# Leaky ReLU and row maximum of the attention scores in one VectorE operation a head

## The chip, the core and the metric

The kernel runs on one core of a Trainium2 chip. Its five engines work from queues of their own: TensorE (PE in the profile, with its weight loads as PEld), VectorE (DVE), ScalarE (ACT), GpSimd (POOL) and SyncE (SP), which only issues DMAs here. They meet through semaphores: an instruction waits until a counter has reached a value, and another one raises it when it ends. The metric is the device time of one execution in microseconds (us).

## The reference

64 graphs of 128 nodes with 256 features each. Two graph attention layers (4 heads of 128, then 1 head of 256) inside a residual, then a graph convolution inside another:

```python
e = leaky_relu(asrc[:, :, None, :] + adst[:, None, :, :], 0.2)   # z -> max(z, 0.2 z)
e = where(mask[..., None], e, -1e9)                              # mask: an edge, or the diagonal
attn = softmax(e, axis=1)
out = einsum("bsdh,bshf->bdhf", attn, xl)                        # heads side by side, or their mean

h = maximum(layernorm(x), 0)
x = x + gat(elu(gat(h, W1, ...)), W2, ...)
h = maximum(layernorm(x), 0)
x = x + h + einsum("bni,doi->bno", h, weights) + take(bias, adj).sum(2)
```

The part that matters here is the softmax of a leaky ReLU: for each target node and head, the maximum of 128 scores, then the exponential of score minus maximum, then the sum.

## The kernel before

Every array of one graph has 128 rows, one for a partition. The work of a graph is cut into some 60 stages, and each engine runs its own list of stages, in `pipeline(engine, [(stage, lag), ...])`: in turn t the engine goes down its list and runs each stage for graph t minus its lag. So the order on an engine is written out by hand, one turn is one graph's worth of work on every engine, and stages of about a dozen different graphs stand in one turn. The middle turns are a hardware loop of 4 turns a round. Stages whose `p` is even or odd only (the loads, `aggregate1`, `largest_labels`, `inverse_std1`, `mask_off_diagonal`) work on two graphs at once, so turns alternate between two kinds. Nothing is scheduled by a program: the semaphores and the lists decide.

The path of the scores of layer 1 (`scores1`, lag 0): TensorE writes z for all four heads, 128 x 512, into the PSUM bank `pZ` (L895, L898); ScalarE's `scaled1` writes 0.2 z into the SBUF tile `L1` (L441); VectorE's `leaky1` makes the maximum of `pZ` and `L1` into `L1` (L729); VectorE's `max1` reduces `L1` to one negated maximum a head in `nmax1` (L734); ScalarE's `exp1` makes the four exponentials with their sums (L446); VectorE's `recip1` (L738) and GpSimd's `normalise1` (L345) make P; TensorE transposes it (L906), and so on. `pZ` is a single bank: `scores1` of the next graph waits for `s_L1`, the end of `leaky1`.

Layer 2 does the same with one head, 128 x 128, in the bank `pC`: `scaled2` (L474), `leaky2` (L765, lag 3, near the end of VectorE's list), `max2` (L769, lag 4, near its head, so directly behind `leaky2` in time), `exp2` (L478), `recip2` (L773), and `normalise2` on VectorE (L779).

Other VectorE stages that will be spoken of: `layer_norm1` (L704), which makes `hn` from `x_all` for TensorE's transpose L867; `elu_max` (L744), the ELU of layer 1, taken below as the mark at which a turn of VectorE begins; `aggregate2` (L794), the mean and variance `mv2` for which GpSimd's `inverse_std2` (L337, L339) waits. GpSimd's list in the order of a turn: L375, L352, L337, L339, then either L321 and L323 or L368, then L359, L345 (`normalise1`) and L329 (`split_h1`, the low part of `h1`).

The place of `leaky1`, `max1` and their neighbours in VectorE's list is this:

```python
(elu_max, 2), (normalise2, 4), (low_rows1, -1), (layer_norm1, -2), (release1, -4), (leaky1, 0),
(aggregate1, -4), (residual2, 7), (max1, 0), (residual1, 4), ...
```

Of the kernel before, what the change touches and what calls it, by code (L numbers as in the profile page):

```python
# [5 lines left out]
def gat_graphconv_block(  # L6
# [47 lines left out]
    def pipeline(eng, steps):  # L54

        lags = [lag for _, lag in steps]
        lo = -(-(max(lags) + 4) // TURN) * TURN
        hi = (G + min(lags)) // TURN * TURN

        def slot(t, place):  # L60
            for stage, lag in steps:
                g = t - lag
                if not isinstance(g, int) or 0 <= g < G:
                    stage(g, (place - lag) % TURN)

# [18 lines left out]
    with ExitStack() as ctx:  # L84
        def sb(name, shape, dt=F32):
            return ctx.enter_context(nc.sbuf_tensor(name, shape, dt))
# [4 lines left out]
        def sem(name):  # L91
            return ctx.enter_context(nc.semaphore(name))
# [84 lines left out]
        L1 = two("L1", [128, H, 128])  # L177
        nmax1 = two("nmax1", [128, H])
# [12 lines left out]
        L2 = two("L2", [128, 128])  # L191
        nmax2 = two("nmax2", [128, 1])
# [20 lines left out]
        pZ = pb("pZ", [128, 512])  # L213
# [3 lines left out]
        pC = 2 * [pb(f"pC{p}", [128, 512]) for p in range(2)]  # L217
# [5 lines left out]
        s_ident, s_consts, s_prep, s_w3T, s_w3ready, s_w1ready, s_w2ready = (  # L223
            sem(n) for n in ("ident", "consts", "prep", "w3T", "w3ready", "w1ready", "w2ready"))
# [5 lines left out]
        s_n0, s_mask, s_xb = sem("n0_done"), sem("mask_done"), sem("x_biased")  # L230
        s_T0, s_hThi, s_hTlo = sem("T0"), sem("hThi"), sem("hTlo")
        s_xl1, s_lo1, s_xlsb = sem("xl1"), sem("rows1_low"), sem("xl_sb")
        s_R1, s_rows1, s_z1, s_sc1, s_L1, s_max1, s_exp1, s_rsum1, s_P1 = (
            sem(n) for n in ("R1", "rows1_sb", "z1", "scaled1", "leaky1", "max1", "exp1", "rsum1_done", "P1_done"))
        s_PT, s_PT1, s_attn1, s_E, s_elu_a, s_h1, s_h1hi, s_h1lo = (
            sem(n) for n in ("PT", "PT1_sb", "attn1", "elu_exp", "elu_a", "h1_done", "h1hi", "h1lo"))
        s_xl2, s_ab2hi, s_n0col, s_ab2, s_xl2sb = sem("xl2"), sem("ab2hi"), sem("n0col"), sem("ab2_done"), sem("xl2_sb")
        s_R2, s_rows2, s_z2, s_sc2, s_L2, s_max2, s_exp2, s_rsum2, s_P2 = (
            sem(n) for n in ("R2", "rows2_sb", "z2", "scaled2", "leaky2", "max2", "exp2", "rsum2_done", "P2_done"))
        s_P2T, s_PT2, s_attn2, s_x2, s_bn2, s_mv2, s_rs2a, s_rs2, s_h2n = (  # L240
            sem(n) for n in ("P2T", "PT2_sb", "attn2", "x2", "bn2_done", "mv2_done", "rs2a", "rs2", "h2n_done"))
        s_T2, s_h2hi, s_h2lo, s_fin, s_out, s_stored = (
# [151 lines left out]
        def _(act):  # L394
# [39 lines left out]
                    act.wait_ge(s_z1, g - 1)  # L434
                act.activation(lhs1[p][0:ROWS1, :], pH[0:ROWS1, 0:128], ACT.Copy).then_inc(s_rows1, 1)

            def scaled1(g, p):
                act.wait_ge(s_z1, g + 1)
                if after(g, 2):
                    act.wait_ge(s_P1, g - 1)  # L440
                act.activation(L1[p][:, :, :].rearrange("p h s -> p (h s)"), pZ[:, :], ACT.Copy, scale=SLOPE).then_inc(s_sc1, 1)  # L441

            def exp1(g, p):
                act.wait_ge(s_max1, g + 1)
                for h in range(H):
# [21 lines left out]
                    act.wait_ge(s_fin, g - 3)  # L467
                act.activation(lhs2[p][0:ROWS, :], pC[p][0:ROWS, 0:128], ACT.Copy).then_inc(s_rows2, 1)

            def scaled2(g, p):  # L470
                act.wait_ge(s_z2, g + 1)
                if after(g, 2):
                    act.wait_ge(s_P2, g - 1)
                act.activation(L2[p][:, :], pC[p][:, 0:128], ACT.Copy, scale=SLOPE).then_inc(s_sc2, 1)  # L474

            def exp2(g, p):
                act.wait_ge(s_max2, g + 1)
                act.activation(L2[p][:, :], L2[p][:, :], ACT.Exp, bias=nmax2[p][:, :],  # L478
                               accum_out=sum2[p][:, :]).then_inc(s_exp2, 1)

            def copy_PT2(g, p):
# [39 lines left out]
            def high_w2(g, p):  # L521
                if not first(g):
# [1 line left out]
                act.wait_ge(s_w2dma, 64)  # L524
                act.activation(w2_hi[:, :, 0:D], w2_f[:, :, :], ACT.Copy).then_inc(s_w2hi, 1)

            pipeline(act, [(scaled2, 4), (exp1, 1), (exp2, 4), (high_w1, -3), (high_w2, 0), (elu_exp, 2), (score_rows2, 3), (copy_b1, -1),
                           (score_rows1, -1), (scaled1, 0), (high_h1, 2), (no_edges, -5), (copy_PT2, 4), (relu_h2, 5),
                           (features2, 3), (copy_PT1, 1), (relu_h, -2), (place_label_rows, 3)])

        @block.vector
        def _(dve):
# [68 lines left out]
            def weigh_w2_dst(g, p):  # L601
# [123 lines left out]
                dve.tensor_tensor(xl[p][:, :], pX[:, :], b1_bc[:, :], ALU.add).then_inc(s_xlsb, 1)  # L725

            def leaky1(g, p):
                dve.wait_ge(s_sc1, g + 1)
                dve.tensor_tensor(L1[p][:, :, :].rearrange("p h s -> p (h s)"), pZ[:, :],  # L729
                                  L1[p][:, :, :].rearrange("p h s -> p (h s)"), ALU.max).then_inc(s_L1, 1)  # L730

            def max1(g, p):
                dve.wait_ge(s_L1, g + 1)
                dve.tensor_reduce(nmax1[p][:, :], L1[p][:, :, :], AX.X, ALU.max, negate=True).then_inc(s_max1, 1)  # L734

            def recip1(g, p):
                dve.wait_ge(s_exp1, g + 1)
# [20 lines left out]
            def low_scores2(g, p):  # L758
                dve.wait_ge(s_ab2hi, g + 1)
                dve.tensor_tensor(ab2[p][:, 3:LO + 4:LO], pY[:, D:C2], ab2[p][:, 2:LO + 3:LO].bitcast(F32),  # L760
                                  ALU.subtract).then_inc(s_ab2, 1)

            def leaky2(g, p):
                dve.wait_ge(s_sc2, g + 1)
                dve.tensor_tensor(L2[p][:, :], pC[p][:, 0:128], L2[p][:, :], ALU.max).then_inc(s_L2, 1)  # L765

            def max2(g, p):
                dve.wait_ge(s_L2, g + 1)
                dve.tensor_reduce(nmax2[p][:, :], L2[p][:, :], AX.X, ALU.max, negate=True).then_inc(s_max2, 1)  # L769
# [26 lines left out]
            def residual2(g, p):  # L796
# [1 line left out]
                dve.wait_ge(s_h2n, g + 1)  # L798
                dve.tensor_tensor(of_graph(x_all, g, D), pF[:, 0:D], of_graph(x_all, g, D), ALU.add).then_inc(s_out, 1)

            pipeline(dve, [(weigh_w2_dst, 0), (max2, 4), (high_scores2, 3), (zero_counts, 3), (take_off_excess, 2), (low_scores2, 3),
                           (weigh_w1_src, -2), (features1, 1), (layer_norm2, 5), (sum_w3, 1), (recip2, 4), (recip1, 1),
                           (elu_max, 2), (normalise2, 4), (low_rows1, -1), (layer_norm1, -2), (release1, -4), (leaky1, 0),
                           (aggregate1, -4), (residual2, 7), (max1, 0), (residual1, 4), (weigh_w1_dst, -2),
                           (largest_labels, 3), (split_w3, 3), (weigh_w2_src, -2), (stats2, 4), (release2, 4),
                           (label_terms, 2), (stats1, -5), (aggregate2, 4), (leaky2, 3), (largest_of_rows, 3),
                           (largest_label, 6)])
# [22 lines left out]
        def _(pe):  # L830
# [174 lines left out]
```

## Time and profile before

| | |
|---|---|
| time, median of 3 runs | 523.26 us (522.91 to 523.29) |
| time of the profiled execution | 523.36 us |
| its span, first to last instruction | 521.6 us |
| busy PE / PEld / DVE / ACT / POOL | 488.1 / 420.0 / 487.1 / 444.9 / 386.5 us |
| the same as share of the span | 94 / 81 / 93 / 85 / 74 % |
| mean granted TensorE clock | 0.993 of full speed |
| mean DMA traffic | 45 GB/s |

"Busy" is the share of the span in which an engine had an instruction under way. Instructions overlap on an engine: the next one starts a little before the one in front has ended. So a step (start to next start) is a better price than a duration, and both are read below. A row of a group gives the line, the engine, the operation, output <- inputs, the shapes, the count, the busy time, the mean duration in ns, and the idle time in front with what ended it.

### The profile page before, as it was taken

How to read it: one execution, taken by the hardware profiler on the slowest of the kernel's cores; microseconds unless marked ns; L12 is line 12 of the kernel's file. 1: busy time of each engine (PE TensorE's matmuls, PEld its weight loads, DVE VectorE, ACT ScalarE, POOL GpSimd, SP SyncE). 2: the span in 40 equal slices, each digit the busy share in tenths (PEclk: the TensorE clock that was granted, in tenths of full speed). 3: DMA queues.
4: the chain of work that ended last, by engine and by line, in shares of the span. 5: the costliest groups of instructions: out<-in, count | busy, mean ns of one | idle time of the engine just before them, and what ended most of it. 6: DMA issues, size and time to landing. Idle time of an engine off the chain costs nothing.

```text
span 521.6 us, 14585 instructions
## 1 busy us (share of the span) xinstructions
PE 488.1 (94%) x3428; PEld 420.0 (81%) x3428; DVE 487.1 (93%) x1437; ACT 444.9 (85%) x1604; POOL 386.5 (74%) x556
## 2 busy tenths in 40 slices
PE   4498999999999999999999999999999999999875
PEld 1377788888888888888888888888888888888764
DVE  7989999999999999999999999999999999999763
ACT  2378999989999999999999999999999999998841
POOL 3276878878787788887777788878777887877642
PEclk9999999999999999999999999999999999999997
DMA  8110101111110111111101111111011111000011
GB/s 237 37 32 8 33 27 53 54 34 53 51 48 24 51 51 51 46 36 51 51 23 49 51 51 51 31 51 51 23 49 51 51 51 33 20 24 21 23 42 41
DMA packets 29148, 23.72 MB, mean 45 GB/s; under 512 B 1976, under 2 KB 28860, under 8 KB 29120
## 3 DMA queue, kind: packets, MB, share of 16 engines
q1 hardware_dynamic: 27328, 21.44, 13.4%
q10 hardware_dynamic: 1792, 1.98, 1.4%
q8 instruction: 9, 0.15, 0.1%
q14 instruction: 19, 0.16, 0.1%
HBM read 14.56 MB, written 8.39 MB: 44 GB/s over the span
## 4 chain that ended last, share of the span: by engine, by line
PE 47%; DVE 23%; issue 16%; POOL 6%; ACT 5%; ACTq 1%; DVEq 1%; POOLq 0%
DVE hn L704 8%; PE pA L913 6%; PE pY L925 4%; PE pY L926 4%; PE pY L927 4%; PE pA L906 3%; POOL P L345 3%; ACT L L441 3%; DVE nmax L734 3%; DVE L L729 3%; PE pC L950 3%; PE pH L867 2%; PE pZ L898 2%; PE pF L969 2%; PE pZ L895 2%
## 5 line engine op out<-in xcount | busy, mean ns | idle before, releaser
L446 ACT ACTIVATE L<-L,nmax 128x128 f32<-128x128 f32 x256 | 100.1, 406 | 8.8 <-DVE nmax L734 8.8
L329 POOL TENSOR_TENSOR h_lo<-h,h_hi 128x512 fp32r<-128x512 f32 x64 | 83.0, 1297 | 17.3 <-ACT h_hi L500 17.3
L352 POOL TENSOR_TENSOR hT_lo<-hT_f,hT_hi 128x256 fp32r<-128x256 f32 x64 | 47.3, 739 | 42.8 <-ACT hT_hi L429 42.6
L925 PE MATMUL pY<-w_hi,h_hi 128*128 128x258 f32 x256 | 76.5, 299 | 0.9 <-POOL h_lo L329 0.6
L926 PE MATMUL pY<-w_lo,h_hi 128*128 128x258 f32 x256 | 72.6, 283 | 0.0
L927 PE MATMUL pY<-w_hi,h_lo 128*128 128x258 f32 x256 | 72.5, 283 | 0.0
L345 POOL TENSOR_TENSOR P<-L,rsum 128x512 f32<-128x512 f32 x64 | 66.5, 1039 | 6.3 <-DVE rsum L738 6.3
L913 PE MATMUL pA<-PT,xl 128*128 128x128 f32 x512 | 67.6, 275 | 0.5 <-ACT PT L454 0.5
L704 DVE TENSOR_SCALAR hn<-x_all,mv,rstd 128x256 f32 (+1 forms) x64 | 64.5, 1007 | 2.1
L913 PEld LDWEIGHTS pA<-PT,xl 128*128 128x128 f32 x512 | 62.9, 192 | 0.7 <-ACT PT L454 0.7
L446 ACT ACTIVATION_READ_ACCUMULATOR L<-L,nmax 128x1 f32 x256 | 52.2, 204 | 0.0
L886 PE MATMUL pX<-w_hi,hT_hi 128*128 128x512 f32 x128 | 50.9, 398 | 0.3 <-DVE xl L725 0.3
L887 PE MATMUL pX<-w_lo,hT_hi 128*128 128x512 f32 x128 | 51.0, 399 | 0.0
L888 PE MATMUL pX<-w_hi,hT_lo 128*128 128x512 f32 x128 | 51.0, 398 | 0.0
L359 POOL TENSOR_TENSOR h2T_lo<-h2T_f,h2T_hi 128x256 fp32r<-128x256 f32 x64 | 48.9, 763 | 1.7 <-ACT h2T_hi L494 1.7
L925 PEld LDWEIGHTS pY<-w_hi,h_hi 128*128 128x128 f32 x256 | 48.3, 189 | 1.6 <-POOL h_lo L329 0.9
L926 PEld LDWEIGHTS pY<-w_lo,h_hi 128*128 128x128 f32 x256 | 48.8, 190 | 0.0
L927 PEld LDWEIGHTS pY<-w_hi,h_lo 128*128 128x128 f32 x256 | 48.5, 190 | 0.0
L375 POOL TENSOR_TENSOR x_all<-x_all,b_bc 128x256 f32 (+1 forms) x64 | 48.1, 752 | 0.0
L441 ACT ACTIVATE L<-pZ 128x512 f32<-128x512 f32 x64 | 38.2, 597 | 9.5 <-PE pZ L898 9.3
L337 POOL TENSOR_TENSOR ve<-mv,eps_col 128x1 f32<-128x1 f32 x64 | 12.1, 190 | 45.6 <-DVE mv L794 44.6
L462 ACT ACTIVATE elu_e<-pA,minus_ones 128x512 f32<-128x512 f32 x64 | 43.6, 682 | 1.9 <-PE pA L913 1.9
(156 smaller groups left out, 1735.7 us busy)
## 6 DMA issues: line engine op xcount, KB each, us to landing
x_all<-in_x SPq DMA_DIRECT2D x32, 256.0 KB, 2.8
out<-x_all SPq DMA_DIRECT2D x32, 256.0 KB, 2.2
adj_all<-in_adj SPq DMA_DIRECT2D x32, 128.0 KB, 2.6
x_all<-in_L_gnn_W ACTq DMA_DIRECT2D x2, 512.0 KB, 5.4
rhs<-lhs SPq DMA_DIRECT2D x64, 6.0 KB
rhs<-lhs SPq DMA_DIRECT2D x64, 1.0 KB
x_all<-in_L_gnn_weights ACTq DMA_DIRECT2D x2, 256.0 KB, 7.7
x_all<-in_L_gnn_att_src ACTq DMA_DIRECT2D x1, 128.0 KB, 6.1
```

Of the source, the lines that this page charges most:

```text
L329: pool.tensor_tensor(h1_lo[p][:, :, :].rearrange("p a b -> p (a b)"), h1[p][:, :], h1_hi[p][:, :, :].rearrange("p a b -> p (a b)").bitcast ...
L345: pool.tensor_tensor(P1[p][:, :, :], L1[p][:, :, :], rsum1[p][:, :].unsqueeze(2).broadcast_to([128, H, 128]), ALU.mult).then_inc(s_P1, 1)
L441: act.activation(L1[p][:, :, :].rearrange("p h s -> p (h s)"), pZ[:, :], ACT.Copy, scale=SLOPE).then_inc(s_sc1, 1)
L446: last = act.activation(L1[p][:, h, :], L1[p][:, h, :], ACT.Exp, bias=nmax1[p][:, h:h + 1], accum_out=sum1[p][:, h:h + 1])
L704: dve.tensor_scalar(hn[p][:, :], of_graph(x_all, g, D), mv1[:, p, 0:1], rstd1[:, p:p + 1], ALU.subtract, ALU.mult).then_inc(s_hn, 1)
L886: pe.matmul(pX[:, :], hT_hi[p][:, k, :], w1_hi[:, k, :], start=(k == 0), stop=False)
L887: pe.matmul(pX[:, :], hT_hi[p][:, k, :], w1_lo[:, k, :], start=False, stop=False)
L888: mm = pe.matmul(pX[:, :], hT_lo[p][:, k, :], w1_hi[:, k, :], start=False, stop=(k == KD - 1))
L913: mm = pe.matmul(pA[:, h * 128:(h + 1) * 128], xl[p][:, h * FH:(h + 1) * FH], PT1[p][:, h, :], start=True, stop=True)
L925: pe.matmul(pY[:, 0:C2], h1_hi[p][:, k, :], w2_hi[:, k, :], start=(k == 0), stop=False)
L926: pe.matmul(pY[:, 0:C2], h1_hi[p][:, k, :], w2_lo[:, k, :], start=False, stop=False)
L927: mm = pe.matmul(pY[:, 0:C2], h1_lo[p][:, k, :], w2_hi[:, k, :], start=False, stop=(k == KH - 1))
```

## The change

`max(z, 0.2 z)` is written as `0.2 (z + relu(4 z))`: for positive z that is 0.2 x 5 z, for negative z 0.2 z. The ScalarE stages `scaled1` and `scaled2` become `extra1` and `extra2` and write `relu(4 z)` instead of `0.2 z`, in the same place and shape. On VectorE, `leaky1` becomes one `tensor_tensor_reduce` for each head: it writes `-0.2 (z + relu(4 z))` over the tile and the minimum over the row into that head's column of `nmax1`. The tile now holds the scores with their sign turned, and its minimum is what the negated maximum was; `exp1` and `exp2` take `scale=-1.0`. `max1` and `max2` are gone. `scores1` waits for `s_max1` where it waited for `s_L1`. Both leaky stages have a wait on `s_ident` more, a counter that is complete early in the kernel. `release1`, which only waits, now stands in front of `layer_norm1`.

```diff
-            def scaled1(g, p):
+            def extra1(g, p):
...
-                act.activation(L1[p][:, :, :].rearrange("p h s -> p (h s)"), pZ[:, :], ACT.Copy, scale=SLOPE).then_inc(s_sc1, 1)
+                act.activation(L1[p][:, :, :].rearrange("p h s -> p (h s)"), pZ[:, :], ACT.Relu, scale=EXTRA).then_inc(s_sc1, 1)
...
-                    last = act.activation(L1[p][:, h, :], L1[p][:, h, :], ACT.Exp, bias=nmax1[p][:, h:h + 1],
+                    last = act.activation(L1[p][:, h, :], L1[p][:, h, :], ACT.Exp, bias=nmax1[p][:, h:h + 1], scale=-1.0,
...
             def leaky1(g, p):
+
+                dve.wait_ge(s_ident, 6)
                 dve.wait_ge(s_sc1, g + 1)
-                dve.tensor_tensor(L1[p][:, :, :].rearrange("p h s -> p (h s)"), pZ[:, :],
-                                  L1[p][:, :, :].rearrange("p h s -> p (h s)"), ALU.max).then_inc(s_L1, 1)
-
-            def max1(g, p):
-                dve.wait_ge(s_L1, g + 1)
-                dve.tensor_reduce(nmax1[p][:, :], L1[p][:, :, :], AX.X, ALU.max, negate=True).then_inc(s_max1, 1)
+                for h in range(H):
+                    last = dve.tensor_tensor_reduce(L1[p][:, h, :], pZ[:, h * 128:(h + 1) * 128], L1[p][:, h, :], -SLOPE, HUGE,
+                                                    ALU.add, ALU.min, nmax1[p][:, h:h + 1])
+                last.then_inc(s_max1, 1)
...
             def leaky2(g, p):
+                dve.wait_ge(s_ident, 6)
                 dve.wait_ge(s_sc2, g + 1)
-                dve.tensor_tensor(L2[p][:, :], pC[p][:, 0:128], L2[p][:, :], ALU.max).then_inc(s_L2, 1)
-
-            def max2(g, p):
-                dve.wait_ge(s_L2, g + 1)
-                dve.tensor_reduce(nmax2[p][:, :], L2[p][:, :], AX.X, ALU.max, negate=True).then_inc(s_max2, 1)
+                dve.tensor_tensor_reduce(L2[p][:, :], pC[p][:, 0:128], L2[p][:, :], -SLOPE, HUGE,
+                                         ALU.add, ALU.min, nmax2[p][:, :]).then_inc(s_max2, 1)
...
-            pipeline(dve, [(weigh_w2_dst, 0), (max2, 4), (high_scores2, 3), (zero_counts, 3), (take_off_excess, 2), (low_scores2, 3),
+            pipeline(dve, [(weigh_w2_dst, 0), (high_scores2, 3), (zero_counts, 3), (take_off_excess, 2), (low_scores2, 3),
...
-                           (elu_max, 2), (normalise2, 4), (low_rows1, -1), (layer_norm1, -2), (release1, -4), (leaky1, 0),
-                           (aggregate1, -4), (residual2, 7), (max1, 0), (residual1, 4), (weigh_w1_dst, -2),
+                           (elu_max, 2), (normalise2, 4), (low_rows1, -1), (release1, -4), (layer_norm1, -2), (leaky1, 0),
+                           (aggregate1, -4), (residual2, 7), (residual1, 4), (weigh_w1_dst, -2),
...
-                    pe.wait_ge(s_L1, g)
+                    pe.wait_ge(s_max1, g)
```

How the instructions stand on VectorE in the middle of the loop, before, from `normalise2` of a turn to its statistics (hn is the layer norm's output, L and nmax the scores and the negated maxima):

```order
L779 TENSOR_SCALAR P<-L,rsum 128x128 [waits P2T,rsum2_done]
L716 TENSOR_TENSOR lhs<-pH,lhs 32x128 [waits rows1_sb]
L704 TENSOR_SCALAR hn<-x_all,mv,rstd 128x256 [waits T0,rs1]
L729 TENSOR_TENSOR L<-pZ,L 128x512 [waits scaled1]
L734 TENSOR_REDUCE nmax<-L 128x4 [waits leaky1]
L784 TENSOR_TENSOR x_all<-pC,x_all 128x256 [waits x_biased,attn2]
```

The same place in the changed kernel (the lines have moved by 1 to 3; the pair of L735 stands there four times, one pair a head):

```order
L780 TENSOR_SCALAR P<-L,rsum 128x128 [waits P2T,rsum2_done]
L719 TENSOR_TENSOR lhs<-pH,lhs 32x128 [waits rows1_sb]
L707 TENSOR_SCALAR hn<-x_all,mv,rstd 128x256 [waits T0,rs1]
L735 ISA L,nmax<-pZ,L 128x128 [waits extra1,ident]
L735 ISA nmax 128x1
...
L785 TENSOR_TENSOR x_all<-pC,x_all 128x256 [waits x_biased,attn2]
```

Two instructions of 512 columns have become eight: each head has an operation over 128 columns and one that writes out one column, the accumulator's. In the turns that have `aggregate1` and `residual2` between `leaky1` and `max1`, the eight stand in front of those two.

The end of VectorE's turn on the scores of layer 2, before:

```order
L794 BN_AGGR mv<-bn 128x2 [waits bn2_done,ident]
L765 TENSOR_TENSOR L<-pC,L 128x128 [waits scaled2]
L769 TENSOR_REDUCE nmax<-L 128x1 [waits leaky2]
L750 CAST ab<-pY 128x2 [waits R2,xl2]
L756 CAST ab<-n_all 128x2 [waits R2,n0_done]
```

and in the changed kernel:

```order
L795 BN_AGGR mv<-bn 128x2 [waits bn2_done,ident]
L769 ISA L,nmax<-pC,L 128x128 [waits extra2,ident]
L769 ISA nmax 128x1
L753 CAST ab<-pY 128x2 [waits R2,xl2]
L759 CAST ab<-n_all 128x2 [waits R2,n0_done]
```

The number of instructions is the same here, two, and the second no longer waits for the first through a semaphore. A turn has 6 VectorE instructions more in all.

## Rows read from the trace of the kernel before

**Rows 1.** Stretch, length; busy us of PE, PEld, DVE, ACT, POOL; clock, DMA, GB/s.
```profile
100.00:380.00 280.00, 276.63 (x1999) 241.16 (x1998) 273.38 (x810) 259.03 (x942) 224.32 (x320) 1.00 0.15 46
```

**Rows 2.** Waits in 100 to 380 us: waiter, awaited: us, times, longest.
```profile
DVE xl L725 <- issue: 0.3, 1, 0.3
...
PEld pH L867 <- DVE hn L704: 8.9, 19, 0.5
PEld pH L958 <- issue: 3.8, 21, 0.2
PEld pC L935 <- issue: 3.1, 10, 0.4
PEld pA L906 <- POOL P L345: 3.0, 9, 0.3
```

**Rows 3.** VectorE, timeline, end of a turn and a long turn; start, duration.
```profile
202.15 0.17 DVE L794 BATCH_NORM_AGGREGATE mv<-bn 128x2 f32<-128x6 f32 x1
202.23 0.26 DVE L765 TENSOR_TENSOR L<-pC,L 128x128 f32<-128x128 f32 x1
202.53 0.29 DVE L769 TENSOR_REDUCE nmax<-L 128x1 f32<-128x128 f32 x1
202.73 0.15 DVE L750 CAST ab<-pY 128x2 fp32r<-128x2 f32 x1
...
204.11 0.16 DVE L738 RECIPROCAL rsum<-sum 128x4 f32<-128x4 f32 x1
204.18 0.66 DVE L744 SCALAR_TENSOR_TENSOR h<-elu_e,pA 128x512 f32<-128x512 f32 x1
204.75 1.04 DVE L779 TENSOR_SCALAR P<-L,rsum 128x128 f32<-128x128 f32 x1
...
206.14 1.35 DVE L704 TENSOR_SCALAR hn<-x_all,mv,rstd 128x256 f32 x1
```

**Rows 4.** VectorE, timeline, the short turn behind it.
```profile
212.22 0.66 DVE L744 SCALAR_TENSOR_TENSOR h<-elu_e,pA 128x512 f32<-128x512 f32 x1
212.79 0.36 DVE L779 TENSOR_SCALAR P<-L,rsum 128x128 f32<-128x128 f32 x1
...
213.50 0.72 DVE L704 TENSOR_SCALAR hn<-x_all,mv,rstd 128x256 f32 x1
214.14 0.68 DVE L729 TENSOR_TENSOR L<-pZ,L 128x512 f32<-128x512 f32 x1
214.74 0.41 DVE L799 TENSOR_TENSOR x_all<-pF,x_all 128x256 f32 x1
215.07 0.67 DVE L734 TENSOR_REDUCE nmax<-L 128x4 f32<-128x512 f32 x1
215.66 0.41 DVE L784 TENSOR_TENSOR x_all<-pC,x_all 128x256 f32 x1
...
218.91 0.65 DVE L744 SCALAR_TENSOR_TENSOR h<-elu_e,pA 128x512 f32<-128x512 f32 x1
```

**Rows 5.** GpSimd, timeline, beside those two turns.
```profile
203.90 0.81 POOL L359 TENSOR_TENSOR h2T_lo<-h2T_f,h2T_hi 128x256 fp32r<-128x256 f32 x1
204.67 1.04 POOL L345 TENSOR_TENSOR P<-L,rsum 128x512 f32<-128x512 f32 x1
206.06 1.27 POOL L329 TENSOR_TENSOR h_lo<-h,h_hi 128x512 fp32r<-128x512 f32 x1 [0.36 <-ACT h_hi L500]
...
212.33 0.74 POOL L359 TENSOR_TENSOR h2T_lo<-h2T_f,h2T_hi 128x256 fp32r<-128x256 f32 x1
213.03 1.04 POOL L345 TENSOR_TENSOR P<-L,rsum 128x512 f32<-128x512 f32 x1
```

**Rows 6.** ScalarE, timeline, two exponentials with their accumulator read between.
```profile
209.18 0.40 ACT L446 ACTIVATE L<-L,nmax 128x128 f32<-128x128 f32 x1 [0.33 <-DVE nmax L734]
209.49 0.19 ACT L446 ACTIVATION_READ_ACCUMULATOR L<-L,nmax 128x1 f32 x1
209.58 0.39 ACT L446 ACTIVATE L<-L,nmax 128x128 f32<-128x128 f32 x1
```

More of the change, by code:

```diff
@@ L38, in gat_graphconv_block @@
     SLOPE = 0.2
+    EXTRA = 4.0
+    HUGE = 3.0e38
     EPS = 1e-5
@@ L232, in gat_graphconv_block @@
         s_xl1, s_lo1, s_xlsb = sem("xl1"), sem("rows1_low"), sem("xl_sb")
-        s_R1, s_rows1, s_z1, s_sc1, s_L1, s_max1, s_exp1, s_rsum1, s_P1 = (
-            sem(n) for n in ("R1", "rows1_sb", "z1", "scaled1", "leaky1", "max1", "exp1", "rsum1_done", "P1_done"))
+        s_R1, s_rows1, s_z1, s_sc1, s_max1, s_exp1, s_rsum1, s_P1 = (
+            sem(n) for n in ("R1", "rows1_sb", "z1", "extra1", "max1", "exp1", "rsum1_done", "P1_done"))
         s_PT, s_PT1, s_attn1, s_E, s_elu_a, s_h1, s_h1hi, s_h1lo = (
@@ L237, in gat_graphconv_block @@
         s_xl2, s_ab2hi, s_n0col, s_ab2, s_xl2sb = sem("xl2"), sem("ab2hi"), sem("n0col"), sem("ab2_done"), sem("xl2_sb")
-        s_R2, s_rows2, s_z2, s_sc2, s_L2, s_max2, s_exp2, s_rsum2, s_P2 = (
-            sem(n) for n in ("R2", "rows2_sb", "z2", "scaled2", "leaky2", "max2", "exp2", "rsum2_done", "P2_done"))
+        s_R2, s_rows2, s_z2, s_sc2, s_max2, s_exp2, s_rsum2, s_P2 = (
+            sem(n) for n in ("R2", "rows2_sb", "z2", "extra2", "max2", "exp2", "rsum2_done", "P2_done"))
         s_P2T, s_PT2, s_attn2, s_x2, s_bn2, s_mv2, s_rs2a, s_rs2, s_h2n = (
@@ L468, in score_rows2, with extra2 @@
                 act.activation(lhs2[p][0:ROWS, :], pC[p][0:ROWS, 0:128], ACT.Copy).then_inc(s_rows2, 1)
-            def scaled2(g, p):
+            def extra2(g, p):
                 act.wait_ge(s_z2, g + 1)
@@ L473, in scaled2 @@
                     act.wait_ge(s_P2, g - 1)
-                act.activation(L2[p][:, :], pC[p][:, 0:128], ACT.Copy, scale=SLOPE).then_inc(s_sc2, 1)
+                act.activation(L2[p][:, :], pC[p][:, 0:128], ACT.Relu, scale=EXTRA).then_inc(s_sc2, 1)
             def exp2(g, p):
                 act.wait_ge(s_max2, g + 1)
-                act.activation(L2[p][:, :], L2[p][:, :], ACT.Exp, bias=nmax2[p][:, :],
+                act.activation(L2[p][:, :], L2[p][:, :], ACT.Exp, bias=nmax2[p][:, :], scale=-1.0,
                                accum_out=sum2[p][:, :]).then_inc(s_exp2, 1)
@@ L525, in high_w2 @@
                 act.activation(w2_hi[:, :, 0:D], w2_f[:, :, :], ACT.Copy).then_inc(s_w2hi, 1)
-            pipeline(act, [(scaled2, 4), (exp1, 1), (exp2, 4), (high_w1, -3), (high_w2, 0), (elu_exp, 2), (score_rows2, 3), (copy_b1, -1),
-                           (score_rows1, -1), (scaled1, 0), (high_h1, 2), (no_edges, -5), (copy_PT2, 4), (relu_h2, 5),
+            pipeline(act, [(extra2, 4), (exp1, 1), (exp2, 4), (high_w1, -3), (high_w2, 0), (elu_exp, 2), (score_rows2, 3), (copy_b1, -1),
+                           (score_rows1, -1), (extra1, 0), (high_h1, 2), (no_edges, -5), (copy_PT2, 4), (relu_h2, 5),
                            (features2, 3), (copy_PT1, 1), (relu_h, -2), (place_label_rows, 3)])
```

## The prediction, made before the changed kernel ran

> **What bounds the kernel now.** I read the busy time of each engine in the steady middle first. From 100 to 380 us TensorE shows 276.63 of 280 us, VectorE 273.38, ScalarE 259.03, GpSimd 224.32, at a full granted clock [rows 1]. TensorE's figure says little, because matmuls overlap in the records; so the waits come next. VectorE waits for another engine for 0.3 us in those 280 [rows 2]: it has no idle time to lose. TensorE does wait: 8.9 us for `hn` from VectorE's L704, 3.8 and 3.1 us at L958 and L935, 3.0 us for GpSimd's P, and smaller ones; they sum to 22.3 us, the four largest of which are shown [rows 2]. VectorE therefore sets the pace, and TensorE is close behind.
>
> The timelines give the pace. VectorE's turns are alternately long and short: L744 starts at 204.18, 212.22 and 218.91, so 8.04 and 6.69 us, on average 7.37 us a graph [rows 3, 4], and 280 / 7.37 is 38 turns in the stretch. TensorE without its waits would need 7.37 - 22.3 / 38 = 6.8 us: that is the floor of anything done to VectorE.
>
> What makes a turn long is GpSimd. In the long turn L779 takes 1.04 us and ends at 205.79, where GpSimd's L345 ends at 205.71; L704 takes 1.35 us and ends at 207.49, where L329 ends at 207.33 [rows 3, 5]. In the short turn the same L779 takes 0.36 us and L704 0.72 [rows 4]. Each time VectorE's instruction started just behind the GpSimd one and did not get on until it was done. [...] So VectorE's busy time holds 0.68 + 0.63 = 1.3 us of blocking in every second turn.
>
> **The change, part by part.** *Removed from VectorE:* in layer 1, L729 and L734, with steps of 0.60 (214.14 to 214.74) and 0.59 us (215.07 to 215.66) [rows 4]; in layer 2, L765 and L769, with steps of 0.30 and 0.20 us (202.23, 202.53, 202.73) [rows 3]. Sum 1.69 us a turn. The 0.30 holds some 0.1 of waiting, since L769 needs what L765 writes.
>
> *Added to VectorE:* five pairs of a 128-column operation and an accumulator read. The trace has no such pair on VectorE. Nearest are its own rows: a 128-column reduction has a step of 0.20 us (L769), a small operation one of 0.07 to 0.08 (L738 to L744, L794 to L765) [rows 3]. That makes 0.28 a pair. The upper end: nothing overlaps, the read starts when the operation has ended, and the next operation when the read has: full durations 0.29 + 0.16 = 0.45 (L769, L738) [rows 3]. Between them lies ScalarE's pair, an exponential over 128 columns and its accumulator read, at 209.58 - 209.18 = 0.40 us [rows 6]; its operation alone is already slower there (0.31 before the read starts). A lower end is 0.20 + 0.07 = 0.27, as nothing here runs 128 fp32 columns in less. I take 0.28, from the rows of the same engine. Five pairs cost 1.40, and the sum is 1.69 - 1.40 = 0.29 us less a turn: 0.07 in layer 1, 0.22 in layer 2. It turns to a loss above 1.69 / 5 = 0.34 us a pair, which is closer to my value than I like.
>
> [...]
>
> *ScalarE:* Relu for Copy and a scale of -1 in the exponential, same shapes and places: nothing. It gets `nmax1` earlier, in half of the turns by the two stages that stood in between; its wait of 0.33 us at L446 [rows 6] is no loss while VectorE sets the pace.
>
> *Waits:* TensorE's next z waits for the minima rather than for the leaky ReLU, at most 0.6 us later. VectorE's L729 ends at 214.14 + 0.68, and TensorE does not write the bank again before the next turn, so nothing is late. The wait on `s_ident` is met from the start, and `release1` only waits for things long done: nothing. No DMA moves.
>
> *What the shift does to the blocking* is the larger part. In the long turn L779 starts 2.60 us after L794 (202.15 to 204.75) and L345 2.52 us after it (204.67) [rows 3, 5]. GpSimd's run up to L345 is set going by L794's result, so it keeps its distance. L779 loses the 0.22 us that layer 2 saves, since that pair stands between L794 and it, and would come at 2.38: behind nothing but L359, and 0.14 ahead of L345. That is how the short turn stands now (212.79 against 213.03) [rows 4, 5], and there it costs 0.36. L704 would then follow about 0.7 us behind and run into the middle of L345 instead of the start of L329: 0.7 instead of 1.35. The long turn would be 8.04 - 0.29 - 0.68 - 0.63 = 6.4 us, the short one at most 6.6 (its L704 hangs on the end of L345 already, and keeps only the savings behind it). That is a mean of 6.5, under TensorE's 6.8: the bound moves to TensorE.
>
> TensorE will not run at its floor. If only the wait for `hn` goes (8.9 / 38 = 0.23), a turn takes 7.37 - 0.23 = 7.14; if every wait goes, 6.8. I take 7.02. The gain is 0.35 us over some 60 turns (64 graphs, less the first and last few, in which the pipeline fills and drains): 21 us. The profiled execution took 523.36 us, 1.8 more than its span of 521.6; less 21 it is 502.4, and the median of the runs stands 0.1 lower: 502 us.
>
> **Rivals.**
> 1. *Only the sum counts:* the pair costs 0.28, but L779 still meets L345 and the turns stay long and short. For it: 0.14 us is a thin margin. Gain 0.29 x 60 = 17 us: 506. Chance 0.15.
> 2. *TensorE's floor:* all its waits go, 0.57 x 60 = 34 us: 489. Against it: 7 us of the waits in rows 2 carry no name, and may hang on GpSimd or ScalarE. Chance 0.08.
> 3. [...] 522 to 524. Chance 0.05.
> 4. *Slower:* the accumulator read waits for the operation in front to leave the pipeline. The place is the five pairs; the point from which it decides is 0.34 us. At 0.40, as on ScalarE, a turn has 0.31 more: 60 x 0.31 = +19 us, 542. At 0.45 it is 0.56 x 60 = +34, 557. For it: ScalarE's pair, and that the operation is of a kind that nothing in this trace shows. Chance 0.20.
> [...]
>
> **How the numbers follow.** My forecast has 0.52: 502 us, its own range 495 to 510. Range for 8 in 10: from 491, below which most of rival 2 lies, to 526, which leaves out rival 4 except where the pair costs just over 0.34 us. A measurement of this kernel tells about 0.2%, 1 us, from no change. Faster: the forecast, rivals 1 and 2, 0.75. Within 0.2%: rival 3, 0.05. Slower: rival 4, 0.20.
>
> **What would show it.** The pair: steps of 0.28 us from one ISA operation to the next. The shift: L779 at 0.3 to 0.4 us and L704 near 0.7 in all turns, turns of equal length, and L744 every 7.0 us. The new bound: VectorE has waits for TensorE or ScalarE again, and TensorE's wait for `hn` is gone. I am wrong if the pair takes over 0.34 us, or if another VectorE instruction takes the blocking that L779 and L704 lose.

## The result

| | before | after |
|---|---|---|
| time, median | 523.26 us (3 runs) | 515.12 us (513.9 to 515.16, 3 runs) |
| span of the profiled execution | 521.6 us | 513.4 us |
| instructions | 14585 | 15065 |

The ratio is 0.984, with a 95% interval of 0.983 to 0.986: faster by 8.1 us. I had said 502, faster by 21. The direction was right and the range held it, but the gain is under half of the forecast one.

The busy time in the same stretch as in [rows 1], with the same columns:

```profile
100.00:380.00 280.00, 279.30 (x2037) 244.42 (x2037) 263.68 (x1062) 260.74 (x962) 228.72 (x326) 1.00 0.15 47
```

VectorE is 9.7 us less busy in 280, the others a little more, since more turns fit in. The waits there (waiter, awaited: us, times, longest; waits of 0.15 us or less are in no such list), to be held against [rows 2]:

```profile
PEld pH L868 <- DVE hn L707: 7.0, 19, 0.4
PEld pH L868 <- issue: 6.7, 20, 0.3
DVE ab L753 <- PE pY L928: 5.7, 19, 0.3
PEld pH L959 <- issue: 4.5, 19, 0.2
PEld pC L946 <- DVE P L780: 3.3, 9, 0.4
...
DVE h L747 <- ACT elu_e L465: 2.2, 9, 0.2
```

VectorE now waits for TensorE and ScalarE, and TensorE still waits for VectorE: 7.0 us for `hn` against 8.9 before, but also 3.3 for P. Neither engine is the bound alone; each waits for the other at some point of the turn.

The groups of the three VectorE lines that GpSimd can block, in that stretch (count, busy us, mean ns):

```profile
L707 DVE TENSOR_SCALAR hn<-x_all,mv,rstd 128x256 f32 (+1 forms) x39 | 34.0, 872 | 1.3
L780 DVE TENSOR_SCALAR P<-L,rsum 128x128 f32<-128x128 f32 x39 | 31.9, 818 | 0.0
L714 DVE TENSOR_SCALAR h2n<-x_all,mv,rstd 128x256 f32 x38 | 20.3, 533 | 0.0
```

The same groups of the kernel before:

```profile
L704 DVE TENSOR_SCALAR hn<-x_all,mv,rstd 128x256 f32 (+1 forms) x38 | 40.3, 1060 | 1.3
L779 DVE TENSOR_SCALAR P<-L,rsum 128x128 f32<-128x128 f32 x38 | 25.5, 672 | 0.0
L711 DVE TENSOR_SCALAR h2n<-x_all,mv,rstd 128x256 f32 (+1 forms) x38 | 15.8, 416 | 0.0
```

The means add up to 2.15 us a turn before and 2.22 after, where all three free would take 0.28 + 0.41 + 0.41 = 1.10: the blocking has not gone, it has moved from L704 to the two others.

The timeline of VectorE shows how (start, duration; in brackets the idle time in front). One turn and the places of the next:

```profile
205.07 0.17 DVE L795 BATCH_NORM_AGGREGATE mv<-bn 128x2 f32<-128x6 f32 x1
205.15 0.26 DVE L769 CUSTOM_DVE_ANT_0 L<-pC,L 128x128 f32<-128x128 f32 x1
205.33 0.08 DVE L769 DVE_READ_ACCUMULATOR2_ANT nmax<- 128x1 f32 x1
205.75 0.16 DVE L753 CAST ab<-pY 128x2 fp32r<-128x2 f32 x1 [0.34 <-PE pY L928]
...
207.48 0.69 DVE L747 SCALAR_TENSOR_TENSOR h<-elu_e,pA 128x512 f32<-128x512 f32 x1 [0.24 <-ACT elu_e L465]
208.08 1.10 DVE L780 TENSOR_SCALAR P<-L,rsum 128x128 f32<-128x128 f32 x1
...
209.52 1.33 DVE L707 TENSOR_SCALAR hn<-x_all,mv,rstd 128x256 f32 x1
210.78 0.28 DVE L735 CUSTOM_DVE_ANT_0 L<-pZ,L 128x128 f32<-128x128 f32 x1
210.99 0.08 DVE L735 DVE_READ_ACCUMULATOR2_ANT nmax<- 128x1 f32 x1
210.99 0.28 DVE L735 CUSTOM_DVE_ANT_0 L<-pZ,L 128x128 f32<-128x128 f32 x1
...
213.28 0.16 DVE L795 BATCH_NORM_AGGREGATE mv<-bn 128x2 f32<-128x6 f32 x1
...
214.41 0.71 DVE L714 TENSOR_SCALAR h2n<-x_all,mv,rstd 128x256 f32 x1
...
215.76 1.03 DVE L780 TENSOR_SCALAR P<-L,rsum 128x128 f32<-128x128 f32 x1
```

GpSimd's timeline beside it:

```profile
204.88 0.74 POOL L355 TENSOR_TENSOR hT_lo<-hT_f,hT_hi 128x256 fp32r<-128x256 f32 x1 [0.47 <-ACT hT_hi L432]
205.58 0.19 POOL L340 TENSOR_TENSOR ve<-mv,eps_col 128x1 f32<-128x1 f32 x1
...
208.06 1.04 POOL L348 TENSOR_TENSOR P<-L,rsum 128x512 f32<-128x512 f32 x1
209.44 1.27 POOL L332 TENSOR_TENSOR h_lo<-h,h_hi 128x512 fp32r<-128x512 f32 x1 [0.34 <-ACT h_hi L503]
...
214.30 0.68 POOL L371 TENSOR_TENSOR mask_all<-mask_all,off_diag 128x256 bf16 x1
...
215.68 1.04 POOL L348 TENSOR_TENSOR P<-L,rsum 128x512 f32<-128x512 f32 x1
```

Several things are to be seen. A fused operation has a step of 0.21 us (210.78 to 210.99), and the accumulator read starts with the next operation and costs nothing; in layer 2 the read starts 0.18 behind the operation and takes 0.08 more where nothing else starts. Then VectorE's lead is gone before it reaches L780: it waited 0.34 us for TensorE at L753 and 0.24 for ScalarE at L747, and L780 starts 0.02 behind L348 and is blocked for all of it. GpSimd is late as well in this turn: its L340, which needs L795's result, stands behind L355, and that one had waited 0.47 for ScalarE. In the next turn L714 starts 0.11 behind L371 and takes 0.71 instead of 0.41, and L780 again comes 0.08 behind L348.

GpSimd's waits for VectorE's statistics in 100 to 380 us, before and after:

```profile
POOL ve L337 <- DVE mv L794: 22.5, 29, 1.1
```

```profile
POOL ve L340 <- DVE mv L795: 9.9, 19, 0.7
```

Such a wait stood in 29 of 38 turns and stands in 19 of 39, so GpSimd's run up to L348 starts less often from VectorE's result.

Measured from L747 to L747, turns now have the lengths 7.72, 7.45, 6.85, 7.15 in a repeating pattern of four, 7.28 on average, where they were 8.1 and 6.7, 7.44 on average. So 0.16 us a turn came out of 0.66 us of VectorE's work (1.68 removed by the mean steps of the four old instructions, 0.84 added for the four operations of layer 1 and 0.18 for the one of layer 2).

### The profile page after: what moved, and what is told of

Read it like the earlier page. It is cut to its first block, busy times and chain, and to the rows that moved or that the text cites. A ratio compares the mean times of both kernels' runs of the same rounds, so it can differ in the third digit from the quotient of the medians.

```text
span 513.4 us, 15065 instructions
## 1 busy us (share of the span) xinstructions
PE 484.8 (94%) x3428; PEld 418.7 (82%) x3428; DVE 460.9 (90%) x1821; ACT 439.9 (86%) x1604; POOL 387.2 (75%) x556
## 3 DMA queue, kind: packets, MB, share of 16 engines
q1 hardware_dynamic: 27328, 21.44, 13.6%
## 4 chain that ended last, share of the span: by engine, by line
PE 86%; issue 4%; ACT 3%; DVE 2%; POOL 2%; ACTq 1%; DMA 0%; DVEq 0%; POOLq 0%
PE pA L914 10%; PE pY L926 6%; PE pY L927 6%; PE pY L928 6%; PE pX L888 6%; PE pX L887 6%; PE pX L889 6%; PE pC L951 5%; PE pA L907 5%; PE pH L868 4%; PE pH L959 3%; PE pF L970 3%; PE pF L972 3%; PE pF L971 3%; PE pZ L896 3%
## 5 line engine op out<-in xcount | busy, mean ns | idle before, releaser
L332 POOL TENSOR_TENSOR h_lo<-h,h_hi 128x512 fp32r<-128x512 f32 x64 | 84.1, 1314 | 20.4 <-ACT h_hi L503 19.8
L355 POOL TENSOR_TENSOR hT_lo<-hT_f,hT_hi 128x256 fp32r<-128x256 f32 x64 | 47.4, 740 | 52.8 <-ACT hT_hi L432 52.7
L348 POOL TENSOR_TENSOR P<-L,rsum 128x512 f32<-128x512 f32 x64 | 66.5, 1039 | 5.6 <-DVE rsum L741 5.6
L735 DVE CUSTOM_DVE_ANT_0 L<-pZ,L 128x128 f32<-128x128 f32 x256 | 58.5, 281 | 1.0 <-ACT L L444 0.9
L449 ACT ACTIVATION_READ_ACCUMULATOR L<-L,nmax 128x1 f32 x256 | 59.1, 231 | 0.0
L707 DVE TENSOR_SCALAR hn<-x_all,mv,rstd 128x256 f32 (+1 forms) x64 | 53.8, 840 | 2.1
L780 DVE TENSOR_SCALAR P<-L,rsum 128x128 f32<-128x128 f32 x64 | 49.0, 766 | 0.1
```

The costliest lines, as they stand in the source:

```text
L332: pool.tensor_tensor(h1_lo[p][:, :, :].rearrange("p a b -> p (a b)"), h1[p][:, :], h1_hi[p][:, :, :].rearrange("p a b -> p (a b)").bitcast ...
L348: pool.tensor_tensor(P1[p][:, :, :], L1[p][:, :, :], rsum1[p][:, :].unsqueeze(2).broadcast_to([128, H, 128]), ALU.mult).then_inc(s_P1, 1)
L707: dve.tensor_scalar(hn[p][:, :], of_graph(x_all, g, D), mv1[:, p, 0:1], rstd1[:, p:p + 1], ALU.subtract, ALU.mult).then_inc(s_hn, 1)
L735: last = dve.tensor_tensor_reduce(L1[p][:, h, :], pZ[:, h * 128:(h + 1) * 128], L1[p][:, h, :], -SLOPE, HUGE, ALU.add, ALU.min, nmax1[p][: ...
```

## Experiments

My theory after the result, A: VectorE's sum no longer sets the turn. What holds it is a ring of VectorE, GpSimd and TensorE, in which GpSimd's operations hold VectorE's up (L780 took 1.03 to 1.10 us where it started 0.02 to 0.10 behind L348, against 0.28 where free) and make it late for TensorE, and beside it a wait of TensorE for the PSUM bank `pH`. Rival B: VectorE's sum sets the turn, and savings add up. Rival C: the blocking only fills idle time. Times are medians of four runs (ten for e3), ratios are against the kernel before, timed beside each; "base" names the kernel edited. By "the port" the expectations mean whatever GpSimd holds VectorE up at: the traces show the holding up and its length (1.04 us for L779 beside L345, 0.28 to 0.36 in the short turns of the kernel before); what it happens at, no run shows.

### Each layer alone (e1, e2)

```diff
 # e1, base: after. leaky2 and max2, scaled2 and exp2 as they were before
+                dve.tensor_tensor(L2[p][:, :], pC[p][:, 0:128], L2[p][:, :], ALU.max).then_inc(s_L2, 1)
+                dve.tensor_reduce(nmax2[p][:, :], L2[p][:, :], AX.X, ALU.max, negate=True).then_inc(s_max2, 1)
 # e2, base: before. Layer 2 as in the changed kernel, (max2, 4) left out of the list
+                dve.tensor_tensor_reduce(L2[p][:, :], pC[p][:, 0:128], L2[p][:, :], -SLOPE, HUGE,
+                                         ALU.add, ALU.min, nmax2[p][:, :]).then_inc(s_max2, 1)
```

> Only layer 1 gets the fused operation; layer 2 keeps its leaky ReLU and its reduction. Theory A (VectorE's sum is no longer what counts, GpSimd's hold on the port and TensorE's handovers are): the four pairs save 1.19 - 0.84 = 0.35 us a turn on VectorE, but the blocking moves with it, so the time falls by less than the 21 us that 0.35 x 60 makes: 513 to 520. Rival B (savings on VectorE simply add up): by its share of the saving, 0.35 of 0.66 us, it gets 0.53 of the 8.1 us: 519.

> Only layer 2 gets the fused operation. It saves 0.50 - 0.18 = 0.32 us a turn on VectorE, all of it between L794 and L779. My prediction as written (the lead of L779 over L345 decides) wants the long turn to go and 505 to 512. Theory A wants some of it to be blocked again: 513 to 521. Rival B: 0.47 of 8.1 us: 519.5.

Layer 1 alone: 516.1 us, ratio 0.987 (0.985 to 0.988), inside A's range and 3 us below B's number. Layer 2 alone: 528.0 us, ratio 1.008 (1.005 to 1.012), **slower**. No theory had a slower one in its numbers; B is out, since 0.32 us less work a turn cannot cost anything there. The runs of e2 spread more than those of any other kernel here, from 525.96 to 532.05 us, and the profile is of the slowest; but even the fastest is slower than every run of the kernel before beside it (at most 523.73). The VectorE groups of e2 in the same stretch:

```profile
L706 DVE TENSOR_SCALAR hn<-x_all,mv,rstd 128x256 f32 (+1 forms) x37 | 38.5, 1040 | 1.2
L779 DVE TENSOR_SCALAR P<-L,rsum 128x128 f32<-128x128 f32 x37 | 35.1, 950 | 0.0
L713 DVE TENSOR_SCALAR h2n<-x_all,mv,rstd 128x256 f32 x36 | 20.2, 560 | 0.0
```

The saving stands in front of L779, as my prediction said, and L779 went from 0.67 to 0.95 us on average and `h2n` from 0.42 to 0.56, with `hn` 0.02 shorter: 0.40 us more a turn blocked for 0.32 saved. It is the very mechanism I had counted on, with the other sign. The turns of the profiled execution are 7.02, 8.33, 7.76 and 7.33 us long. The whole outcome hangs on tenths: in the steady parts of the kernels before and after, L779 (L780) took 0.28 to 0.30 us wherever it started 0.10 to 0.17 ahead of GpSimd's `normalise1`, and 1.0 to 1.1 wherever it started 0.02 to 0.10 behind it. Further ahead it was no better: 0.36 us long at 0.24 ahead in the kernel before, 0.70 at 0.58 ahead in e2. In one turn of four of e2 the saving arrived whole, and put L779 just behind the start of the GpSimd operation in front of `normalise1`:

```profile
214.77 0.70 DVE L779 TENSOR_SCALAR P<-L,rsum 128x128 f32<-128x128 f32 x1
```

```profile
214.65 0.73 POOL L361 TENSOR_TENSOR h2T_lo<-h2T_f,h2T_hi 128x256 fp32r<-128x256 f32 x1
215.35 1.03 POOL L347 TENSOR_TENSOR P<-L,rsum 128x512 f32<-128x512 f32 x1
```

It started 0.58 ahead of L347 and took 0.70; in the kernel before, 0.24 ahead, it took 0.36 [rows 4, 5]. Both ended 0.12 behind the start of `normalise1`. So the traces of these three kernels show one narrow place at which L779 is free, 0.10 to 0.17 us ahead, and a saving can carry it in or out.

### Work added (e3)

```diff
 # base: after; in leaky1, behind the four fused operations
+                for k in range(2):
+                    dve.tensor_reduce(idle_out[:, k:k + 1], ident[:, :], AX.X, ALU.max)
```

> The changed kernel with two reductions of a constant 128 x 128 tile more a turn on VectorE, behind the fused operations of layer 1, about 0.40 us a turn; their result is not used. Theory A: VectorE has slack in waits and in blocking, so most of it is absorbed: under 8 us more, 515 to 523. Rival B (VectorE's sum sets the pace): 60 x 0.40 = 24 us more, 539.

524.5 us (ratio 1.002, 1.001 to 1.003), 9.4 more than the changed kernel, where the added 0.40 us a turn make 24. VectorE's groups:

```profile
L708 DVE TENSOR_SCALAR hn<-x_all,mv,rstd 128x256 f32 (+1 forms) x38 | 40.2, 1058 | 1.3
L783 DVE TENSOR_SCALAR P<-L,rsum 128x128 f32<-128x128 f32 x38 | 29.0, 763 | 0.0
...
L740 DVE TENSOR_REDUCE idle_out<-ident 128x1 f32<-128x128 f32 x76 | 17.8, 272 | 0.0
```

It is a bit over what A gave (under 8) and far from B. More than half of the added work was absorbed. With a sum of work still 0.26 us a turn under that of the kernel before it is no faster than that one, so the sum is not what sets the time.

### GpSimd's hold on VectorE (e4, e7, e8)

```diff
 # base: after. e7 has the first edit, e8 the second, e4 both
-                dve.tensor_scalar(P2[p][:, :], L2[p][:, :], rsum2[p][:, :], None, ALU.mult).then_inc(s_P2, 1)
+                dve.wait_ge(s_ident, 6)
+                dve.tensor_scalar(P2[p][:, :], L2[p][:, :], rsum2[p][:, :], 0.0, ALU.mult, ALU.add,
+                                  accum_out=unused[p][:, :]).then_inc(s_P2, 1)
...
-                dve.tensor_scalar(hn[p][:, :], of_graph(x_all, g, D), ...
+                dve.tensor_scalar(hn[p][:, 0:255].rearrange("p (a b) -> p a b", a=3),
+                                  x_all[:, bass.ds(g * D, 255)].rearrange("p (a b) -> p a b", a=5), ...
+                dve.tensor_scalar(hn[p][:, 255:256], x_all[:, bass.ds(g * D + 255, 1)], ...
```

In e4 `normalise2` writes an accumulator that is not used, and `layer_norm1` is written over 255 columns, seen as 5 x 51 in and 3 x 85 out, with one column beside it. "Neither" in its expectation means these two operations.

> [...] Theory A, port part: neither waits for GpSimd any more, 0.25 and 0.40 us in every turn instead of 0.85 and 0.79 on average; TensorE no longer waits for hn and P; a turn is 7.0 to 7.15 us, set by TensorE with the wait for the pH bank: 500 to 508. Rival C (the pH bank and ScalarE hold the pace and the blocking only fills the time in between): unchanged, 514 to 516. [...]

> The changed kernel with normalise2 alone in the accumulator form. It no longer waits 0.5 us for GpSimd on average, but layer_norm1 does, and may take over the wait. Theory A: 509 to 514; rival C (blocking fills idle time): 514.5 to 516.

> The changed kernel with layer_norm1 alone in the split form; normalise2 stays blocked. TensorE's wait for hn (7.0 us in 280) goes, its wait for P (3.3) stays. Theory A: 509 to 514; rival C: 514.5 to 516.

Measured: e4 507.8 us (ratio 0.971, 0.969 to 0.972), e7 507.1 (0.970, 0.968 to 0.972), e8 518.5 (0.992, 0.989 to 0.994). C is out: with one instruction changed in form (e7), 8 us go. e7 lies below A's range, e8 above both.

What the form does is seen in e4. VectorE's and GpSimd's timelines:

```profile
205.60 0.34 DVE L785 TENSOR_SCALAR_CACHE_REDUCE P<-L,rsum 128x128 f32<-128x128 f32 x1
205.86 0.08 DVE L785 DVE_READ_ACCUMULATOR P<-L,rsum 128x1 f32 x1
```

```profile
205.57 1.04 POOL L349 TENSOR_TENSOR P<-L,rsum 128x512 f32<-128x512 f32 x1
```

It starts 0.03 us behind GpSimd's L349, where the old form took 1.1 us, and takes 0.34. So the form that also writes an accumulator is not held up by this GpSimd operation. Every one of the 39 in the stretch of e7 is free (0.33 to 0.34 us, started 0.02 to 0.33 behind `normalise1`), and with it L708, `layer_norm1` in its old form:

```profile
L708 DVE TENSOR_SCALAR hn<-x_all,mv,rstd 128x256 f32 x39 | 17.3, 443 | 1.3
L782 DVE TENSOR_SCALAR_CACHE_REDUCE P<-L,rsum 128x128 f32<-128x128 f32 x39 | 13.3, 340 | 0.0
```

0.44 us instead of 0.87: no longer held up at `normalise2`, VectorE gets there 0.01 to 0.34 us before the end of `normalise1` and 0.56 to 0.68 before GpSimd starts `split_h1`. One blocked instruction had thrown the next into the second block: wherever `normalise2` was blocked in the kernels before and after, `layer_norm1` started 1.46 us behind `normalise1`, which is where `split_h1` starts in many turns.

The other edit failed at what it was for. In e8 the 255-column operation still takes 0.41 us where it is free and up to 1.36 where `split_h1` (L332) has just started:

```profile
L707 DVE TENSOR_SCALAR hn<-x_all,mv,rstd 128x255 f32 x38 | 32.6, 859 | 1.3
```

That is how the 256-column operation of the changed kernel behaves: 0.41 us at 202.18, 1.33 at 209.52, where `split_h1` had started 0.08 before it. So the edit freed nothing, and it adds a one-column operation of 0.26 us. The 3.4 us that e8 loses on the changed kernel fit that, and e4 is the same as e7. TensorE's wait for `hn`, which e8's expectation wanted gone, is 8.4 us in the stretch (7.0 in the changed kernel). In e4 `layer_norm1` takes 0.45 us on average, but it takes 0.44 in e7 without the edit, so what frees it there is `normalise2`. No run shows whether another form of `layer_norm1` would be free.

TensorE's waits in e4, of which this is the only one on the list, in every turn:

```profile
PEld pH L874 <- issue: 13.6, 40, 0.3
```

### The bank pH (e5, e12)

"issue" means that the profile names no one. But the timelines of the changed kernel do. TensorE's transpose of `h2n` into the bank, ScalarE's second read of it, and the weight load of the transpose of `hn` into the same bank:

```profile
202.41 0.38 PE L959 MATMUL pH<-ident,h2n 128*128 128x128 f32 x2
```

```profile
203.11 0.38 ACT L497 ACTIVATE h2T_hi<-pH 128x256 fp32r<-128x256 f32 x1
```

```profile
203.60 0.20 PEld L868 LDWEIGHTS pH<-ident,hn 128*128 128x128 f32 x2 [0.34 <-issue]
```

L868 starts 0.11 us after L497 ends, although `hn` was there at 202.59 (L707, 202.18 + 0.41). The code has that wait, `s_h2hi` in `transpose_h`. Giving the two transposes a bank each was not tried. Work that does not need the bank can fill the wait:

```diff
 # base: e4 for e5, after for e12
-(transpose_h, -2), (scores2, 3), (project2, 2),
+(scores2, 3), (transpose_h, -2), (project2, 2),
```

> The kernel of e4, and in TensorE's list scores2 stands in front of transpose_h instead of behind it. In e4 TensorE waits in every turn about 0.34 us at transpose_h, with no awaited engine named; by the code it can be ScalarE's second read of the pH bank (relu_h2). Theory A, bank part: scores2 needs nothing from pH and takes 0.17 us of TensorE, so it fills half of that wait; a turn is 6.98 instead of 7.15 us, and the time 507.8 - 0.17 x 60 = 497.6, 496 to 500. Rival D (the whole ring of VectorE, ScalarE and TensorE is as long as the turn, so that the wait only moves elsewhere): 506 to 508.5.

> The changed kernel with scores2 in front of transpose_h and nothing else; both VectorE operations can be blocked by GpSimd as before. It completes a square with the changed kernel, e7 and e9. If the two losses are separate, it gains what e9 gained over e7, 5.6 us: 509.5. If the blocking decides (a quarter of the turns wait for ScalarE's read of the pH bank only every second time, the others for hn), it gains less: 511 to 515. A new phase between VectorE and GpSimd could also cost it, as in e2: over 515.

e5: 501.5 us (ratio 0.958, 0.956 to 0.960). e12: 510.8 (0.977, 0.975 to 0.979). Both gain, 6.4 us on e4 and 4.3 on the changed kernel, so D, by which the wait only moves elsewhere, is out. With `normalise2` still blocked the filling is worth less, so the two losses are not quite separate. e5 is 4 us above the 497.6 expected and outside its range. Its whole list of waits of 100 to 380 us, without GpSimd's and ScalarE's:

```profile
DVE ab L757 <- PE pY L934: 8.4, 39, 0.4
...
DVE h L751 <- ACT elu_e L466: 5.6, 20, 0.3
DVE x_all L791 <- PE pC L957: 4.9, 24, 0.3
DVE xl L732 <- issue: 0.3, 1, 0.3
```

TensorE has no wait left on the list, and its turn is 7.03 us; it is 7.04 in e9 and e11 below, which also list none. So this, not 6.8, is the floor of its work as far as the runs show.

### The change without the blocking (e6, e10, e11) and the best version (e9)

```diff
 # e6, base: before, both edits of e4. e10, base: before, the edit of normalise2 alone
 # e9, base: after, the edit of normalise2 and scores2 in front of transpose_h. e11, base: before, the same two
```

> The kernel before, with normalise2 and layer_norm1 in the forms of e4. VectorE's sum is then 1.69 us a turn for leaky ReLU and maximum, and no blocking: the 1.03 us that these two and layer_norm2 had above their shortest steps goes, and about 0.2 comes for the slower forms; 7.44 - 0.8 is under what TensorE needs, so a turn would again be 7.15 us, as in e4. Theory A: 506 to 511; the change is then worth next to nothing once the port is out of the way, at most 3 us. Rival B: the change keeps its 8 us or more beside it, so this one is at 515 or above.

> The kernel before with normalise2 alone in the accumulator form. VectorE's sum is 0.66 us a turn larger than in e7, so layer_norm1 stands later against GpSimd's split_h1 and may be blocked. If only the port mattered: 507, as e6 and e7. If VectorE's sum matters once more in this form: a turn without blocking is 7.44 - 1.03 + 0.1 = 6.5 us of VectorE, still under TensorE, so 507 to 509.

> The kernel before with both edits of e9. It differs from e9 by the change alone. Theory A: the change is worth nothing where TensorE's work sets the turn, so 500 to 503, within 1.5 us of e9. Rival B (the change keeps its 8 us wherever it stands): 508 to 510.

> The changed kernel with normalise2 in the accumulator form and scores2 in front of transpose_h; layer_norm1 as it was. In e5, with both VectorE operations in slow forms, no wait of TensorE was left and a turn took 7.03 us; in e7 layer_norm1 was not blocked once normalise2 had its other form. So TensorE's own work sets the turn at 7.03 here too: 500 to 502, as e5. If layer_norm1 gets blocked again, since the turns are shorter: 503 to 510.

| us, median | as in the change | with the old leaky ReLU and maximum | difference |
|---|---|---|---|
| nothing else edited | 515.1 | 523.3 | -8.1 |
| normalise2's form and split layer_norm1 (e4, e6) | 507.8 | 507.5 | +0.3 |
| normalise2's form (e7, e10) | 507.1 | 507.8 | -0.7 |
| the same and scores2 first (e9, e11) | 501.6 | 502.2 | -0.6 |

Once `normalise2` is no longer held up (0.34 us in every turn of e7), the change is worth nothing that can be told: the interval of e9's ratio is 0.956 to 0.961, that of e11's 0.959 to 0.963. All four times lie in the ranges that A gave. VectorE's busy time in e10 and e7, which differ by the change alone, columns as in the first group:

```profile
100.00:380.00 280.00, 280.00 (x2075) 249.86 (x2074) 259.63 (x879) 263.81 (x980) 229.88 (x334) 1.00 0.15 47
```

```profile
100.00:380.00 280.00, 280.00 (x2079) 250.26 (x2078) 236.31 (x1115) 264.54 (x980) 230.52 (x334) 1.00 0.16 47
```

VectorE is busy 259.6 us in the one and 236.3 in the other, and TensorE runs 2075 and 2079 matmuls. The work that the change saves is saved in e7 too, 0.6 us a turn by these figures, and turns into waiting. The best times found are 501.5 (e5) and 501.6 (e9, with one edit less), 13.5 under the changed kernel. e11 reaches 502.2 without the change.

## Why the prediction was right and wrong

- **What bounds the kernel** was read half right. VectorE had little idle time, 6.6 us of 280 [rows 1], but 1.05 us of each turn's busy time was blocking (2.15 - 1.10), so "it sets the pace" did not mean that its work does. e10 keeps all of VectorE's work and takes 507.8. I had counted only 1.3 us of blocking in every second turn, 0.65 a turn, because I took 0.36 and 0.72 us as free; the same instructions take 0.28 and 0.41 when they are. The mean turn was 7.44, not the 7.37 of the two turns that I had measured.
- **The sum** was right in sign and too small. I took 0.28 us a pair, with 0.27 as the lower end, and a saving of 0.29 a turn; measured is 0.21 for the four of layer 1, 0.18 in layer 2 (0.26 where the engine then waits), so 0.84 + 0.18 in place of 1.40, and a saving of 0.66 a turn. The accumulator read costs next to nothing behind a further operation. Rival 4, a pair at 0.40 or 0.45, did not come.
- **The step that failed** is the shift of the blocking: "L779 loses the 0.22 us that layer 2 saves ... and would come at 2.38: behind nothing but L359, and 0.14 ahead of L345." Over the stretch L779 started 2.56 us behind L794 on average; L780 starts 2.75 behind L795, later and not earlier. By turn, in the order of the cycle of four, it was 2.55, 2.60, 2.49, 2.49 and is 2.57, 2.95, 3.01, 2.49. The last two are the turns of the timeline above (205.07 to 208.08, 213.28 to 215.76): the lead was spent on waits for TensorE and ScalarE, and on a block at `h2n`. Its premise failed too, that GpSimd's run "is set going by L794's result, so it keeps its distance". `normalise1` started 2.73, 2.52, 2.73 and 2.41 behind L794, and starts 2.73, 2.73, 2.99 and 2.40 behind L795. GpSimd now has no listed wait for that result in half of the turns, and at 204.88 it is ScalarE that sets it going. So L780 is free in one turn of four only, takes 0.90 to 1.10 us in the others, and went from 0.67 to 0.82 on average. I had measured one distance in one turn and kept everything else fixed. In these traces VectorE, given less work, gets ahead, meets its next partner earlier and waits there: its listed waits went from 0.3 to 9.9 us in 280. e2 has layer 2's saving alone, and it costs 5 us. The turns did not become equal. Of my two signs of being wrong, the second came in part: `h2n` took some of the blocking.
- **The bound after it**, TensorE, was named rightly, its size was not. I subtracted the 22.3 us of weight-load waits in full and got 6.8 us; the turn without a listed wait is 7.03 (e5). A wait of the weight load is not all lost: in e4 it waits 0.35 us in each turn (13.6 us, 40 times) while the matmul records fill 280.00 of 280, and when e5 takes this wait away the turn falls by 0.11 only, from 7.147 to 7.034. My 7.02 was thus the floor itself, and the change alone does not reach it. The wait for the bank `pH` at L868, 6.7 us in 280 after the change, 2.2 before by the list of waits, was for me one of the waits without a name.
- **Turns to microseconds:** e5 took 0.41 us off a turn (7.44 to 7.03) and 21.7 off the time: 53 turns' worth, not 60. By difference, the filling and draining of the pipeline, about 11 turns, did not get shorter.
- **How the 0.66 us went:** blocking +0.07 (2.15 to 2.22), turn -0.16, and so by difference 0.43 into waits of VectorE. The list names 9.9 us in 280, 0.26 a turn; the rest is in waits that no list names. Rival 3, at 522 to 524, gave the change next to nothing; more blocking took 0.07 only, and the change still gained 8.1.
- **Set at nothing**, the moved waits, Relu for Copy and the scale in the exponential: no wait on `s_max1` shows up in the lists. None of the three was tried by itself.

Not settled: why the phases lock just where they do, and so why the two layers together gain 8.1 us when alone one gains 6.9 and the other loses 5.0. I can show the blocks in each timeline, but not derive them. Whether a `layer_norm1` that is never held up would gain more is open too, since the edit for it did not free it (0.41 to 1.36 us in e8).

## What to carry to other kernels

A busy engine without idle time is not yet the bound. Compare the durations of one instruction within the trace. If they range from 0.3 to 1.0 us by what another engine does, try that first: here it was worth more than less work (e10: 15 us, where the change brought 8, and the 8 were then gone). A saving in front of such an instruction can have either sign, so it has to be measured, and a forecast has to carry both signs. For that forecast, take the distance to the partner in every turn of the cycle and not in one, and look at the partner's operation in front as well: too early was blocked as too late was (0.70 us at 0.58 ahead, 1.10 at 0.02 behind). For the floor of TensorE take a turn in which it does not wait, not its turn less the waits of its weight loads. And look at the durations in the trace for whether an edit of an access pattern has done anything: in e8 it had not.

## What the runs showed of the hardware beyond expectation

The fused VectorE operation with its accumulator read: a step of 0.21 us for 128 fp32 columns from PSUM and SBUF, the read hidden. A `tensor_scalar` over 128 fp32 columns that also writes an accumulator took 0.34 us beside a running GpSimd operation that stretched the plain form to 1.10. Beside the same kind of GpSimd operation the plain form ended 0.12 us behind the start of `normalise1` whether it had started 0.17, 0.24 or 0.58 ahead of it (0.29, 0.36 and 0.70 us long). The operation over 255 columns, written as 5 x 51 in and 3 x 85 out, took 0.41 us when free, like the one over 256, and up to 1.36 when blocked (e8).
